# Second sweep of a two-layer graph network: dot products' multiplications on ScalarE, plain one-hots on GpSimd, a new order on VectorE

## What was changed

Three parts. ScalarE forms the products of the gathered rows with the edge's three directions, in six operations of 128 x 128, as the last step of its slot; GpSimd keeps the two additions. GpSimd makes the plain one-hots, after its gather and ahead of the additions, into a ring of four groups where there were two. On VectorE the one-hot step is gone, and the turned one-hot and the accumulation stand ahead of softplus.

```diff
--- before.py
+++ after.py
@@ -1170,7 +1170,7 @@
         ilb = sb("ilb", [P, U, GE], scope=sweep2)
         ef = sb("ef", [P, R, 2, D], scope=sweep2)
         hs = sb("hs", [P, 2, P], scope=sweep2)
-        oh = sb("oh", [P, 2, 2, P], scope=sweep2)
+        oh = sb("oh", [P, R, 2, P], scope=sweep2)
         ohs = sb("ohs", [P, 2, 2, SH - 1, P], scope=sweep2)
         ohT = sb("ohT", [P, 2, GE], F32R, scope=sweep2)
         P0c = sb("P0c", [P, 2, 2, 2 * HID], scope=sweep2)
@@ -1255,16 +1255,23 @@
                 def dots(g, c, n):
 
                     r, u = c % R, c % 2
-                    gp.wait_ge(xj_in[c % R], turn_of(c, n) * 32)
-                    after(gp, oh_ready, g)
-                    after(gp, msg_ready, g - 1)
-                    gp.tensor_tensor(dot[:, u, :, :, :], xj[:, r, :, P:D].rearrange("p k (m n) -> p k m n", m=3),
-                                     ed[:, c, :, DIR:DIR + SH - 1].unsqueeze(3).to_broadcast([P, 2, 3, P]), ALU.mult).then_inc(dot_mul, 1)
                     gp.wait_ge(dot_mul, g + 1)
                     gp.tensor_tensor(dot[:, u, :, 0, :], dot[:, u, :, 0, :], dot[:, u, :, 1, :], ALU.add).then_inc(dot_add, 1)
                     gp.wait_ge(dot_add, g + 1)
                     gp.tensor_tensor(dot[:, u, :, 0, :], dot[:, u, :, 0, :], dot[:, u, :, 2, :], ALU.add).then_inc(dot_ready, 1)
-                pipelined(gp, (2, dots), (0, gather), ring=U)
+
+                def one_hot(g, c, n):
+
+                    gp.wait_ge(ed2[c], n * 16)
+                    if not first(g, R):
+                        gp.wait_ge(sum_ready, upto(g - R))
+                        gp.sem_inc(issue2, 1)
+                        gp.wait_ge(oh_sh_ready, g - (R - 1))
+                    gp.sem_inc(issue2, 1)
+                    for k in range(2):
+                        ins = gp.tensor_scalar(oh[:, c % R, k, :], iota[:, :], ed[:, c, k, IL:IL + 1], None, ALU.is_equal)
+                    ins.then_inc(oh_ready, 1)
+                pipelined(gp, (0, gather), (2, one_hot), (2, dots), ring=U)
 
             @block.tensor
             def _(pe):
@@ -1290,7 +1297,7 @@
                         if alone or k == 0:
                             after(pe, acc2_done, upto(g - 1) + k)
                         for m in range(4):
-                            pe.matmul(psA[:, P * m:P * m + P], mm_sb[:, u, k, P * m:P * m + P], oh[:, u, k, :],
+                            pe.matmul(psA[:, P * m:P * m + P], mm_sb[:, u, k, P * m:P * m + P], oh[:, c % R, k, :],
                                       start=((alone or k == 0) and m == 0), stop=False)
                         mm = pe.matmul(psA[:, P:D], mm_sb[:, u, k, D:D + P], ohs[:, u, k, :, :].rearrange("p m n -> p (m n)"),
                                        start=False, stop=(alone or k == 1))
@@ -1344,10 +1351,20 @@
                         act.wait_ge(oh_ready, g + 1)
                         after(act, sum_ready, upto(g - 2))
                         for k, m in which:
-                            ins = act.activation(ohs[:, u, k, m - 1, :], oh[:, u, k, :], ACT.Copy, scale=ed[:, c, k, DIR + m - 1:DIR + m])
+                            ins = act.activation(ohs[:, u, k, m - 1, :], oh[:, c % R, k, :], ACT.Copy, scale=ed[:, c, k, DIR + m - 1:DIR + m])
                         if which[-1] == (1, 3):
                             ins.then_inc(oh_sh_ready, 1)
                     return step
+
+                def dot_products(g, c, n):
+                    r, u = c % R, c % 2
+                    act.wait_ge(xj_in[r], turn_of(c, n) * 32)
+                    after(act, msg_ready, g - 1)
+                    for k in range(2):
+                        for m in range(3):
+                            ins = act.activation(dot[:, u, k, m, :], xj[:, r, k, P * (m + 1):P * (m + 2)], ACT.Copy,
+                                                 scale=ed[:, c, k, DIR + m:DIR + m + 1])
+                    ins.then_inc(dot_mul, 1)
 
                 def inner_out(g, c, n):
                     act.wait_ge(ip_ready, g + 1)
@@ -1372,7 +1389,7 @@
                     ins.then_inc(p0c_ready, 1)
                 act.preload_act_table_set("natural_log_exp_and_others")
                 pipelined(act, (2, inner_out), (3, scaled_rows((0, 1), (0, 2))), (1, node_part), (2, log_part),
-                          (3, scaled_rows((0, 3), (1, 1), (1, 2), (1, 3))), ring=U)
+                          (3, scaled_rows((0, 3), (1, 1), (1, 2), (1, 3))), (2, dot_products), ring=U)
 
             @block.vector
             def _(v):
@@ -1434,23 +1451,13 @@
                     if mixed(g):
                         add_sums(g, 0, blocks(v, g)[0])
 
-                def one_hot(g, c, n):
-
-                    u = c % 2
-                    v.wait_ge(ed2[c], n * 16)
-                    after(v, oh_sh_ready, g - 1)
-                    after(v, sum_ready, upto(g - 2))
-                    for k in range(2):
-                        ins = v.tensor_scalar(oh[:, u, k, :], iota[:, :], ed[:, c, k, IL:IL + 1], None, ALU.is_equal)
-                    ins.then_inc(oh_ready, 1)
-
                 def turned_one_hot(g, c, n):
 
                     u = c % 2
                     v.wait_ge(ilb_in[c], n * 16)
                     after(v, hid_ready, g - 1)
                     v.tensor_scalar(ohT[:, u, :], ilb[:, c, :], pcol[:, 0:1], None, ALU.is_equal).then_inc(ohT_ready, 1)
-                pipelined(v, (3, one_hot), (3, weights), (4, accumulate_first), (4, target), (3, messages), (2, softplus), (0, turned_one_hot), (4, accumulate),
+                pipelined(v, (3, weights), (4, accumulate_first), (4, target), (3, messages), (0, turned_one_hot), (4, accumulate), (2, softplus),
                           (1, products), ring=U)
 
 
```

## What the kernel has to compute

```python
p0, p1 = split_irreps(irrep_linear(x, W_pre0, b_pre0, W_pre1))
ip1 = jnp.einsum('eum,eum->eu', p1[edge_dst], p1[edge_src]) / 3.0
s0 = jnp.concatenate([p0[edge_dst], p0[edge_dst], ip1], axis=-1)
...
w = ssp(edge_attr @ W_f1) @ W_f2 * (ssp(s0 @ W_s1) @ W_s2)   # ssp = softplus - log 2
w1, w2, w3, w4 = jnp.split(w, 4, axis=-1)
x0e, x1e = split_irreps(x[edge_src])
sh0, sh1 = (edge_sh[:, 0], edge_sh[:, 1:4])
out0 = w1 * x0e * sh0[:, None] + w4 * (jnp.einsum('eum,em->eu', x1e, sh1) / jnp.sqrt(3.0))
out1 = w2[:, :, None] * x0e[:, :, None] * sh1[:, None, :] + w3[:, :, None] * x1e * sh0[:, None, None]
out = jax.ops.segment_sum(merge_irreps(out0, out1), edge_dst, num_segments=1250)
```

## Where the time went without the edit

| what | value |
|---|---|
| median of 3 runs | 1145.2 us (1144.97 to 1147.05) |
| profiled execution: its own time, and its span | 1147.83 us, 1146.1 us |
| busy share of the span: TensorE, VectorE, ScalarE, GpSimd | 81%, 76%, 41%, 64% |
| plain one-hots on VectorE (line 1444), one of two in a group | 0.281 us mean between 700 and 1050 us |
| multiplication of the dot products on GpSimd (line 1261) | 1.470 us mean |
| the two additions of the dot products on GpSimd (lines 1264, 1266) | 0.726 and 0.729 us mean |
| one scaled one-hot on ScalarE (line 1347), six in a group | 0.388 us mean |
| products on VectorE (line 1384) | 0.952 us mean |
| ScalarE's wait for the transposes, 700 to 1050 us (54 groups) | 116.8 us |

### Its profile

One profiled execution on the slowest core, in us unless ns is written; L12 is line 12 of the kernel. 1 busy time (PEld: TensorE's weight loads), 2 busy tenths in 40 slices (PEclk: granted clock), 3 DMA queues, 4 the chain that ended last, 5 costly groups with the idle time before them and its releaser, 6 DMA issues. The chain is left out here.

```text
span 1146.1 us, 22684 instructions
## 1 busy us (share of the span) xinstructions
PE 928.5 (81%) x5515; PEld 602.7 (53%) x5516; DVE 870.5 (76%) x2261; ACT 473.9 (41%) x1431; POOL 735.5 (64%) x776
## 2 busy tenths in 40 slices
PE   3656688519999998687599999999999999999863
PEld 1123233105455554476366666666666666666643
DVE  6765544317777777784499899998999999999867
ACT  2343434203233332275344545545455454555520
POOL 3777777757777776000577777777777777777710
PEclk9676989859999999799699999999999999999996
DMA  9545566647777777012887788888888788888602
GB/s 337 218 193 199 219 238 240 236 142 216 215 213 213 213 214 200 3 65 91 264 256 240 244 244 242 249 238 239 248 236 245 236 252 243 240 242 247 191 1 92
DMA packets 130321, 239.33 MB, mean 209 GB/s; under 512 B 58069, under 2 KB 70907, under 8 KB 130141
## 3 DMA queue, kind: packets, MB, share of 16 engines
q0 software_dynamic: 39840, 164.07, 42.8%
q1 hardware_dynamic: 90044, 74.39, 23.0%
q10 hardware_dynamic: 384, 0.28, 0.1%
HBM read 184.55 MB, written 54.12 MB: 208 GB/s over the span
## 5 line engine op out<-in xcount | busy, mean ns | idle before, releaser
L889 PE MATMUL ps<-ring,aw 128*128 128x512 f32 x332 | 186.6, 650 | 19.4 <-DVE aw L837 14.0
L1251 POOL DMA_INDIRECT ring<-tab_d,ed x166 | 160.6, 967 | 64.8 <-issue 27.6
L806 POOL DMA_INDIRECT ring<-xt_d,ed x166 | 157.8, 950 | 59.6 <-issue 38.7
L484 POOL DMA_INDIRECT slots_d<-stage,stage_pos x157 | 156.9, 999 | 47.9 <-issue 46.3
L1293 PE MATMUL ps<-oh,mm_sb 128*128 128x128 f32 x1328 | 184.0, 281 | 4.5 <-DVE acc L1421 4.5
L1261 POOL TENSOR_TENSOR dot<-ring,ed 128x768 f32<-128x768 f32 x83 | 122.0, 1470 | 92.3 <-issue 71.2
L1293 PEld LDWEIGHTS ps<-oh,mm_sb 128*128 128x128 f32 x1328 | 161.0, 191 | 20.7 <-issue 13.7
L1347 ACT ACTIVATE ohs<-oh,ed 128x128 f32<-128x128 f32 x498 | 161.4, 388 | 2.1 <-DVE oh L1444 2.1
L1295 PE MATMUL ps<-ohs,mm_sb 128*128 128x384 f32 x332 | 134.6, 487 | 0.0
L598 PE MATMUL ps<-wf,x 32*128 32x512 f32 x320 | 69.8, 820 | 59.1 <-ACT stage L526 45.0
L1355 ACT ACTIVATE ipT<-ps 128x256 f32<-128x256 f32 x83 | 31.8, 383 | 192.6 <-PE ps L1278 192.6
(11 more groups left out here) (235 smaller groups left out, 1756.3 us busy)
## 6 DMA issues: line engine op xcount, KB each, us to landing
ef<-slots_d SPq DMA_DIRECT2D x83, 512.0 KB, 4.4
ilb<-f_d SPq DMA_DIRECT2D x83, 128.0 KB, 3.8
tab_d<-tabrow SPq DMA_DIRECT2D x5, 896.0 KB, 3.6
ed<-slots_d SPq DMA_DIRECT2D x166, 8.0 KB, 3.3
ring<-xt_d,ed POOLq DMA_INDIRECT x166, 3.8
ring<-tab_d,ed POOLq DMA_INDIRECT x166, 4.8
xt_d<-x SPq DMA_DIRECT2D x10, 257.0 KB, 3.2
out<-outrow SPq DMA_DIRECT2D x5, 512.0 KB, 2.8
```

Of the source, the lines that this page charges most:

```text
L484: g.indirect_dma_start(slots_d[:, :], bass.IndirectOffsetOnAxis(ap=stage_pos[:, q, k:k + 1], axis=0), stage[:, q, k, :], None).then_inc(sc ...
L806: gp.indirect_dma_start(xg[:, c, k, :], None, xt_d[:, :], bass.IndirectOffsetOnAxis(ap=ed[:, c, k, JD:JD + 1].bitcast(I32), axis=0))\
L889: pe.matmul(ps[:, 2 * u, :], aw[:, r, k, :], xg[:, c, k, 0:D], start=(alone or k == 0), stop=(alone or k == 1))
L1251: gp.indirect_dma_start(xj[:, r, k, :], None, tab_d[:, :], bass.IndirectOffsetOnAxis(ap=ed[:, c, k, JD:JD + 1].bitcast(I32), axis=0))\
```

## A guess before measuring

The prediction took a loop between VectorE and TensorE as the bound. Softplus adds 0.21 us, at most 0.1 comes back: 0.11 to 0.21 us a group, 9 to 17 us over 83 groups; forecast 1158 us, range 1146 to 1172.

## Measured

Slower: a run takes 1.5% more time than it did.

| | before | after |
|---|---|---|
| median | 1145.53 us (4 runs, 1144.97 to 1147.05) | 1165.1 us (4 runs, 1161.04 to 1165.76) |
| ratio to before | | 1.0149, 95% interval 1.0123 to 1.0174 |
| span of the profiled run | 1146.1 us | 1162.8 us |
| products, first start to last start (82 intervals) | 535.7 us | 550.7 us |
| slot (interval between two products), median | 6.50 us | 6.69 us |

The profiled spans differ by 16.7 us, of which the second sweep holds 15.1 (82 x 0.184 us, by the mean intervals 6.532 and 6.716). Its first products start 1.05 us later and the stretch behind its last products is 0.6 us longer. The medians differ by 19.6 us.

What follows compares the result with a forecast made beforehand.

Steps and rivals of the forecast that it cites:

- A loop, not a sum of work, sets the slot: Second sweep: a loop between VectorE and TensorE, not one engine's work, sets the 6.49 us a group.
- The work taken off VectorE lies beside the path: VectorE's plain one-hots, 0.47 us for two, run while TensorE has the loop in hand.
- Softplus is free ahead of accumulate and costs 0.21 us behind it: On VectorE, softplus runs during a wait today; behind accumulate it stands inside the loop and adds 0.21 us a group.
- Up to 0.1 us back, because accumulate might start earlier: On VectorE in the second sweep, accumulate may start earlier, taking back at most 0.1 us a group.
- The longer way of the dot products costs nothing: VectorE waits about 0.7 us less slot growth for dot products, within about 1 us of room before accumulate: likeliest no cost.
- The faster case: VectorE's own queue holds accumulate; the freed 0.4 us moves products forward 0.1 us a group net: 1137 us, chance 0.13.

## Afterwards

### Why the prediction was right

The forecast was 1158 us, within 1146 to 1172; 1165.1 us were measured, against 1145.5 before. The main cause of the loss: softplus was put behind the accumulation on VectorE, into the loop of two engines that sets the pace of the second sweep, and its 0.20 us came on top of every one of its 83 slots. The slot went from 6.50 to 6.69 us. With the old order put back in the changed kernel the slot was 6.50 us again and the time 1.0024 of the kernel before; with the new order alone in the kernel before, no work moved, the slot was 6.70 us and the time 1.0158 of it.

- **A loop, not a sum of work, sets the slot: right.** VectorE's products release TensorE's transposes; TensorE runs on to its second sums; accumulate waits for those; the products follow. Accumulate started 4.94 us after the end of the products both before and after the change. The strongest proof is the kernel in which the loop was cut (on TensorE the sources ahead of the second sums, on VectorE the products ahead of accumulate): 6.01 us a slot, 1109.8 us, TensorE busy 299.55 of 300 us.
- **The work taken off VectorE lies beside the path: right.** VectorE's busy share between 700 and 1000 us fell from 91% to 83%, and the time turned into a longer wait for the second sums, 1.02 us in a slot. The Trainium skill says, in Perfetto Trace Analysis, section Identifying the Most-Contended Engine, that the engine with the highest occupancy should be eased first, with TensorE judged by its weight loads and its share of peak instead. Weight loads took 68% of that stretch, so by occupancies VectorE at 91% came first. The trace does not bear the rule out for this sweep: VectorE was eased to 83% with the new order and to 87% with the old one put back, and the time rose with the one and did not fall with the other (1.0024). The next step that the Trainium skill gives, in the same page's section Optimization Strategy, is to find the gaps of the engine in question and what ends them. With TensorE as that engine the trace agrees: its gap of 0.42 us ahead of the transposes ended with the products, and with that gap closed the kernel gained 3.45%.
- **Softplus is free ahead of accumulate and costs 0.21 us behind it: right.** One place earlier, still behind the turned one-hot, it gave 6.50 us; done twice behind accumulate it gave 6.89.
- **Up to 0.1 us back, because accumulate might start earlier: wrong.** It started not a hundredth earlier (4.94 us after the products in both, as the median of the sweep too), since TensorE's second sums and not VectorE's queue release it. So the cost was the upper end of the 0.11 to 0.21 us that were forecast, and 1165 us lies above the middle value of 1158. Of the 19.6 us between the medians the slots show 15.1, inside the 9 to 17 us of the forecast; about 1.6 lie ahead of and behind the sweep in the two profiles, which the forecast had not reckoned with, and the last 2.9 are scatter between the profiled executions and the medians.
- **The longer way of the dot products costs nothing: right, though their time was put too long.** The forecast had them ready 4.8 us after the logarithm; its own terms, 1.26, 1.9 and 1.5 us, add up to 4.7, and in the changed kernel it was 4.5 (909.74 to 914.27), because ScalarE's operations overlap at their ends. So VectorE was held back by 0.12 us a slot and not by the 0.5 us forecast (0.7 less the growth of the slot), ahead of a wait of 1.02 us for the second sums that took it up. With the old order put back the wait for the dot products was 0.37 us a slot, and the median slot 6.50 us all the same.
- **The faster case** wanted accumulate to be held by VectorE's own queue. It was not, as the 4.94 us show.

What the two moves are worth in themselves came out only once the loop was opened by those two reorderings. The dot products' multiplications on ScalarE are then worth about 4 us by the medians (1109.5 us with them alone and 1109.8 with both moves, 1113.6 with the old split). The one-hots on GpSimd add nothing to that; alone they make GpSimd the limit (6.75 us of its own work and gaps in a slot, 1166.2 us).

### What to carry to other kernels

Before work is moved off a busy engine, follow one round of the pipeline: which operation ends each engine's idle time, and does the chain come back to where it began? If it does, and no engine's own work is longer than the loop, what stands in the loop sets the pace, and the order of an engine's queue decides what stands in it: the same 0.2 us operation was free ahead of the step that waits and cost its whole time behind it. And where a loop goes through two orders, both have to be changed: in the changed kernel products ahead of accumulate alone left it at +0.3% of the kernel before, TensorE's sources ahead of its second sums alone at +6.3%, and both together at -3.5%. A list of waits does not show all of this: an operation held back by less than the overlap with the one ahead of it shows no idle time (0.12 us a slot here), only a longer time from start to start.

### What the runs showed of the hardware

- A plain one-hot of 128 x 128 took 0.615 us on GpSimd (mean of 104) and 0.281 us on VectorE, 2.2 times as long. The Trainium skill's GPSIMD Engine Reference, section Engine selection, gives about 2 times for operations with two inputs and roughly line rate for one input; this operation has one tensor and a per-partition scalar as inputs, and the trace puts it with the slower kind.
- On ScalarE the six multiplications took 1.85 us back to back, 0.29 us each from start to start (median), though the mean of one is listed as 0.386 us: neighbours overlap by 0.09 us, and the sum of means (2.3 us) would have overstated the chain by 0.5 us.
- The turned one-hot, unchanged in shape, took 0.43 us on average before and 0.345 us after the change (54 and 52 of them between 700 and 1050 us). Why was not tried; ahead of accumulate it lies in VectorE's free time and does not touch the slot.
